# A mask by 16-bit products on TensorE, unread products in its waits, and maxima and keys one unit later

## The chip, the cores and the metric

The kernel runs on all eight cores of one Trainium2 chip, two cores to each of four sequences. The time is that of the slowest core, in device microseconds; before the change it is 534.44 us, the median of three runs (534.24 to 535.04).

## What is computed

A model of two layers on four sequences of 1024 rows and 128 channels. The change lies in the first layer's banded attention with 16 heads of 8 channels: blocks of 128 queries look at their own and the previous block of keys, and each query r sees the keys r+1 to r+128 of these 256.

```python
def _swa(xn, Wqkv, bqkv, Wp, bp):           # H = 16 heads, E = 8, W = 128
    q, k, v = heads of xn @ Wqkv + bqkv
    ...                                     # kc, vc: previous block and own block
    scores = jnp.einsum('bhnre,bhnse->bhnrs', qb, kc) / np.float32(np.sqrt(E))
    r = jnp.arange(W)[:, None]
    s = jnp.arange(2 * W)[None, :]
    band = (s >= r + 1) & (s <= r + W)
    ...                                     # the first block has no previous one
    scores = jnp.where(mask[None, None], scores, jnp.float32(-1e+30))
    attn = jax.nn.softmax(scores, axis=-1)
    out = jnp.einsum('bhnrs,bhnse->bhnre', attn, vc)
    ...
xn = _ln(x, g1, b1)
attn_out = _swa(xn, Wqkv_a, bqkv_a, Wp_a, bp_a)
ssm_out = _linattn(xn, Wqkv_s, bqkv_s, Wo_s, bo_s)
mixed = (attn_out + ssm_out) @ Wo + bo
```

A causal linear attention stands beside it, then come a gated feed-forward part and an MLP. The second layer is an attention with 16 heads of 64 channels and a feed-forward part whose operands are rounded to four bits.

## The kernel before

Every core computes the whole first layer of its sequence and, of the second, every other block of queries. Its 1024 rows are eight tiles of 128.

The engines each have their own program, and semaphores join them. The order around the change is written out by hand. **Setup**: VectorE centers and scales x (`center`, `scale_xn`, `scale_xa`), GpSimd takes the powers for it (`rstd`), TensorE transposes xa (`transpose_tiles`, product line L1236) and makes queries, keys and features (`wide`). SyncE then issues 48 transfers (`stack`, L421) which lay the high and the low halves of queries and keys side by side in groups of rows, in two chunks: chunk 0 for the first 256 positions, chunk 1 for the others. TensorE goes on with the values `v0`, `v1`, the transposed keys `ktok` and the chunk products `kv` of the linear attention. `filled`, `by_v` and `by_a` count what TensorE filled and what VectorE and ScalarE drained; `begin(name)` waits until the job before it on the same pair of PSUM banks is drained.

**The banded part** has 32 units (`NU`), four to a block of 128 queries. Unit k is a quarter of the heads. Per unit TensorE makes

- scores (`unit_scores`, S): 4 products of 32 rows, queries by keys. VectorE (`unit_max`, L996 to L1000) overwrites the part outside the band and takes the negated maximum of each row.
- keys (`unit_keys`, T): the same scores transposed, with the maxima added by a product with ones, 12 products of 32 rows. ScalarE takes the exponential (L683). GpSimd then clears the two triangles outside the band with two `affine_select` (L536, L538), and counts in `win_cut`.
- values (`unit_values`, V): 8 products of 128 rows by 32 columns, recorded as 16, summed over the four units of a block in the upper pair of banks.

Once a block VectorE splits the maxima in two halves (`split_max`, L1012 and L1013), TensorE transposes them (`transpose_max`, M, L1314) and ScalarE copies them to `negm` (L670). In round k TensorE issues S(k), T(k-6), in every fourth round from k = 4 on M(k/4 - 1), and V(k-8). S, T and M take the three lower pairs of PSUM banks in turn, in the order that `ring_order` writes out (`ring_free` waits until the user three places back is drained). `beside_window` puts small steps of the linear attention beside it on VectorE, among them in round 4 the masking of kv (L971).

The constant `MASK_ON_PE` is already in the code and is False: where it is True, the mask is added to the transposed scores by a product of an identity (`ident_b`) and a 16-bit band of -1e30 (`band_b`), and no select runs on GpSimd.

All products stand at line L1215 (`mm`), whatever calls it, and transposes at the line of their call. The rows tell them apart by tiles: kst,qst is S; negm,ones_r and qst,kst are T; probs with work, linT or sumT is V; cst,probs at L1314 is M. An f32 product is recorded as two.

Of the kernel before, what the change touches and what calls it, by code (L numbers as in the profile page):

```python
# [24 lines left out]
BF16 = mybir.dt.bfloat16  # L25
# [7 lines left out]
P = 128  # L33
# [66 lines left out]

NU = 4 * T


# [9 lines left out]
def ring_order():  # L113

    out = []
    for k in range(NU + 8):
        if k < NU:
            out.append(("S", k))
        if 0 <= k - 6 < NU:
            out.append(("T", k - 6))  # L120
        if k % 4 == 0 and 4 <= k <= NU:
            out.append(("M", k // 4 - 1))
    return out
# [18 lines left out]
NSET = 5  # L142
MASK_ON_PE = False


def program(nc, x, head_w, wv_t, wo_t, wtab, vtab, rtab, ctab, w_gate, w_up, w_down, out):


    with ExitStack() as ctx:
        def sb(name, shape, dt=F32):  # L150
            return ctx.enter_context(nc.sbuf_tensor(name, shape, dt))

        def sem(name):
            return ctx.enter_context(nc.semaphore(name))

        def sig(name, per_seq, before=0):
            return Signal(sem(name), per_seq, before)
# [51 lines left out]
        wmax = sb("wmax", [P, 2, 4, 4])  # L209
        ones_r = sb("ones_r", [P, P], F32R)  # L210
        red = sb("red", [P, P])
        poke = sb("poke", [P, 4])
# [104 lines left out]
        feat = sig("features", 3)  # L317
        state_step = sig("state_step", T - 2)
        stack_zero = sem("stack_zeroed")
        aug_set = sem("vaug_set")  # L320
# [139 lines left out]
        @block.gpsimd  # L460
        def _(pool):
            pool.memset(mhalf[:, :], -0.5).then_inc(pool_const, 1)
            pool.memset(ones[:, :], 1.0).then_inc(pool_const, 1)
# [154 lines left out]
        def _(act):  # L618
# [14 lines left out]
            for b in range(NB):  # L633
# [31 lines left out]

                for k in range(NU + 8):
                    if k % 4 == 0 and 4 <= k <= NU:
                        n = k // 4 - 1
                        act.wait_ge(*max_tr(b, n + 1))
                        act.activation(negm[n % 2][:, :, :].rearrange("p g q -> p (g q)"), unit_psum("M", n)[:, 0, :],  # L670
                                       ACT.Copy).then_inc(max_in.sem, 1)
                    i = k - 6
                    if 0 <= i < NU:
                        act.wait_ge(*win_st(b, i + 1))
                        if i >= 4:
                            act.wait_ge(*win_pv(b, i - 3))
                        S = unit_psum("T", i)[:, :, :].rearrange("p b (g h q) -> p (b g) h q", g=2, h=2)
                        p = pt[i % 4]
                        if i < 4:
                            act.activation(p[:, :, 1, :], S[:, :, 1, :], ACT.Exp, scale=WIN_SCALE)\  # L680
                               .then_inc(win_exp.sem, 1)
                        else:
                            act.activation(p[:, :, :, :].rearrange("p a h q -> p (a h q)"),  # L683
                                           S.rearrange("p a h q -> p (a h q)"), ACT.Exp, scale=WIN_SCALE)\
                               .then_inc(win_exp.sem, 1)
                    if k >= 11 and (k - 11) % 4 == 0 and (k - 11) // 4 < T - 1:
                        evac_num((k - 11) // 4 )
                evac_num(T - 1)
# [152 lines left out]
        def _(dve):  # L841
# [86 lines left out]
            for b in range(NB):  # L928
# [23 lines left out]
                for k in range(2):  # L952
# [4 lines left out]
                    for u in range(4):  # L957
                        for gi in range(2):
# [5 lines left out]
                    dve.tensor_tensor(val[:, 4 * k:4 * k + 4, :], m[:, :, C:2 * C],  # L964
                                      bcm(row[:, R_BV + C:R_BV + 2 * C], 4), ALU.add).then_inc(by_v.sem, 1)
                def beside_window(s):

                    if s == 4:

                        full("kv")  # L970
                        dve.tensor_tensor(tmp[:, 0:T - 1, :], jtiles("kv")[:, 0:T - 1, :],  # L971
                                          bcm(cst[:, C_BLK:C_BLK + P], T - 1), ALU.mult).then_inc(by_v.sem, 1)
                    if s == 5:
# [239 lines left out]
        def _(pe):  # L1213
            def mm(o, lhsT, rhs, start=True, stop=True, **kw):
                return pe.matmul(o, lhsT, rhs, start=start, stop=stop, **kw)  # L1215


            pe.wait_ge(loaded, 16 * 4)
            pe.wait_ge(pool_const, 4)
            pe.wait_ge(abs_sums, 2)  # L1220
            mm(bank(7)[:, 0:2], ones[:, :], rsum[:, :]).then_inc(set_pe, 1)

            for b in range(NB):
# [39 lines left out]

                begin("ktok")
                pe.wait_ge(*feat(b, 1))
                for t in range(T):
                    ins = pe.transpose(jtiles("ktok")[:, t, :], kf[:, t * P:(t + 1) * P], ident)
                end(ins)
                begin("kv")
                drained(pe, b, "ktok")  # L1270
                drained(pe, b, "v1")
                for n in range(T - 1):
                    ins = mm(jtiles("kv")[:, n, :], ktok[:, n, :], val[:, n, :])
                end(ins)

                pe.wait_ge(set_a, 3)

# [91 lines left out]

                for k in range(NU + 8):  # L1370
                    if k < NU:
                        unit_scores(k)
                    if 0 <= k - 6 < NU:
                        unit_keys(k - 6)
                    if k % 4 == 0 and 4 <= k <= NU:
                        transpose_max(k // 4 - 1)
                    if 0 <= k - 8 < NU:
                        unit_values(k - 8)
                for h in range(2):
# [344 lines left out]
```

## Time and profile before

| | us |
|---|---|
| median of three runs | 534.44 |
| the profiled execution | 534.31 |
| its span, core 4, the slowest | 532.5 |
| spans of all cores | 526.0 to 532.5 |
| TensorE busy (share of the span) | 424.2 (80%) |
| VectorE | 304.9 (57%) |
| ScalarE | 231.7 (44%) |
| GpSimd | 224.6 (42%) |

The granted clock is a share of TensorE's 2.4 GHz: 1.00 is 2.4 GHz and 0.50 is 1.2 GHz. In the groups of rows a duration is that of one instruction or of a merged row of several; those of products include the time until their results are out, which the next product overlaps. From one weight load (PEld) to the next kind of weight load is the time that a kind holds the engine.

### The profile page before, as it was taken

The page shows a single profiled execution, that of the slowest core. Times are in us where ns is not written, and L with a number is a line of the kernel's source. Part 1 is how long each engine was busy: PE and PEld are TensorE (multiplying, and loading weights), DVE is VectorE, ACT ScalarE, POOL GpSimd, SP SyncE. Part 2 cuts the span into 40 slices and gives each one's busy share as a digit, 9 for nine tenths or more (in the row PEclk, how much of TensorE's full clock was granted, in tenths as well). Part 3 has the DMA queues.
Part 4 walks back from the last instruction along what each step waited for, and adds up shares of the span by engine and source line. Part 5 has one row for each costly group of instructions (what it writes and reads, how often), then busy time and mean ns, then how long its engine had stood idle before and what let it go on. Part 6 is the DMA issues. An engine that isn't in the chain of part 4 may idle for free.

```text
span 532.5 us, 7259 instructions; the slowest of 8 cores (526.0 to 532.5 us)
## 1 busy us (share of the span) xinstructions
PE 424.2 (80%) x2827; PEld 315.4 (59%) x2827; DVE 304.9 (57%) x519; ACT 231.7 (44%) x414; POOL 224.6 (42%) x183
## 2 busy tenths in 40 slices
PE   0484699999998754458893679998999899999986
PEld 0253477777875211015763557886877678777875
DVE  3266675444306666773857247675666666766653
ACT  0260233333442212105331246666677776765563
POOL 6670033443450100002794994098000796598000
PEclk9995555555558776568898599999999999999999
DMA  7014300000009000000000000000000000000000
GB/s 209 15 41 114 84 1 2 2 1 1 2 6 234 0 0 1 0 0 1 1 1 0 0 0 2 1 0 1 1 1 1 0 1 1 1 1 1 1 1 21
DMA packets 6130, 10.01 MB, mean 19 GB/s; under 512 B 1296, under 2 KB 4432, under 8 KB 5712
## 3 DMA queue, kind: packets, MB, share of 16 engines
q1 hardware_dynamic: 5520, 8.34, 6.1%
q10 hardware_dynamic: 576, 1.20, 0.7%
q8 instruction: 23, 0.38, 0.3%
q14 instruction: 11, 0.09, 0.1%
HBM read 6.13 MB, written 0.26 MB: 12 GB/s over the span
## 4 chain that ended last, share of the span: by engine, by line
PE 48%; DVE 25%; issue 12%; ACT 7%; POOL 6%; DMA 1%; DVEq 0%; ACTq 0%; POOLq 0%
PE pair L1215 39%; PE pair L1544 5%; DVE pair L999 4%; DVE wmax L1000 3%; DVE probs L1054 2%; ACT probs L748 1%; POOL fp_w L590 1%; DVE red L1060 1%; DMA xs<-x 1%; POOL st L476 1%; DVE tmp L866 1%; PE pair L1554 1%; ACT L748 1%; PE pair L1236 1%; ACT pt_hi L756 1%
## 5 line engine op out<-in xcount | busy, mean ns | idle before, releaser
L1157 DVE TENSOR_TENSOR pt_lo<-pair,pt_hi 128x512 fp32r<-128x512 f32 x80 | 53.8, 689 | 41.1 <-ACT pt_hi L756 41.1
L756 ACT ACTIVATE pt_hi<-pair 128x512 fp32r<-128x512 f32 x80 | 46.0, 596 | 50.9 <-PE pair L1544 50.9
L1140 DVE TENSOR_REDUCE nm<-pair 128x1 f32<-128x1024 f32 (+1 forms) x64 | 52.3, 817 | 12.1 <-PE pair L1215 12.1
L748 ACT ACTIVATE probs<-pair,nm 128x1024 f32<-128x1024 f32 (+1 forms) x64 | 50.7, 792 | 8.5 <-DVE nm L1140 8.4
L1215 PE MATMUL pair<-pt_hi,vhl 128*128 128x256 f32 (+2 forms) x128 | 49.6, 404 | 2.6 <-DVE pt_lo L1157 2.6
L1215 PE MATMUL pair<-x_hi,y_hi 128*128 128x512 f32 x96 | 41.6, 433 | 9.9 <-DVE y_lo L1134 5.4
L574 POOL TENSOR_TENSOR fp_a<-fp_a,qsc 128x704 f32<-128x704 f32 (+2 forms) x4 | 5.9, 1485 | 96.8 <-DVE qsc L890 55.0
L1544 PE MATMUL pair<-cst,probs 128*128 128x128 f32 x320 | 45.4, 272 | 0.9 <-DVE hh L1177 0.9
L683 ACT ACTIVATE probs<-pair 128x1024 f32<-128x1024 f32 x28 | 28.6, 1022 | 37.0 <-PE pair L1215 37.0
L590 POOL TENSOR_SCALAR fp_w<-fp_a 128x704 f32<-128x704 f32 (+2 forms) x20 | 43.2, 2159 | 1.8
L999 DVE COPY_PREDICATED pair<-cst,pair 128x512 f32<-128x512 int32 x28 | 19.4, 692 | 40.5 <-issue 40.4
L1215 PE MATMUL pair<-pt_lo,vhl 128*128 128x256 f32 (+2 forms) x128 | 40.7, 323 | 0.0
L536 POOL TENSOR_SCALAR_AFFINE_SELECT probs<-probs 128x512 f32<-128x512 f32 x28 | 17.8, 634 | 53.0 <-ACT probs L683 53.0
L1544 PEld LDWEIGHTS pair<-cst,probs 128*128 128x128 f32 x320 | 37.7, 140 | 2.2 <-issue 1.0
L1215 PE MATMUL pair<-x_hi,y_lo 128*128 128x512 f32 x96 | 34.7, 361 | 0.0
L1215 PE MATMUL pair<-x_lo,y_hi 128*128 128x512 f32 x96 | 34.7, 361 | 0.0
L1215 PEld LDWEIGHTS pair<-qst,kst 32*128 32x128 f32 x240 | 33.3, 327 | 0.0
L538 POOL TENSOR_SCALAR_AFFINE_SELECT probs<-probs 128x512 f32<-128x512 f32 x32 | 20.3, 634 | 30.4 <-ACT probs L680 30.4
L1215 PE MATMUL pair<-qst,kst 32*128 32x128 f32 x240 | 32.6, 361 | 0.0
L1215 PE MATMUL pair<-negm,ones_r 32*128 32x256 f32 (+1 forms) x128 | 31.4, 486 | 0.8 <-DVE wmax L1000 0.8
L1054 DVE TENSOR_TENSOR probs<-pair,cst 128x512 f32<-128x512 f32 x32 | 20.9, 673 | 16.0 <-PE pair L1215 16.0
L1215 PEld LDWEIGHTS pair<-pt_hi,vhl 128*128 128x128 f32 x128 | 24.4, 191 | 8.2 <-DVE pt_lo L1157 4.3
(265 smaller groups left out, 977.7 us busy)
## 6 DMA issues: line engine op xcount, KB each, us to landing
wts<-wtab SPq DMA_DIRECT2D x1, 1216.0 KB, 13.3
hw<-head_w SPq DMA_DIRECT2D x1, 1024.0 KB, 6.9
wo<-wo_t SPq DMA_DIRECT2D x2, 512.0 KB, 12.8
qst<-q_hi SPq DMA_DIRECT2D x8, 96.0 KB, 2.3
kst<-k_hi SPq DMA_DIRECT2D x8, 96.0 KB, 2.3
cst<-ctab ACTq DMA_DIRECT2D x1, 523.0 KB, 10.5
xs<-x SPq DMA_DIRECT2D x1, 512.0 KB, 7.1
wv<-wv_t SPq DMA_DIRECT2D x1, 512.0 KB, 10.0
```

What stands on the lines that cost most here:

```text
L536: pool.affine_select(p[:, :, 0, :], p[:, :, 0, :], pattern=[[0, 4], [-1, P]], base=-1, channel_multiplier=1, compare_op=ALU.is_ge, fill=ze ...
L538: pool.affine_select(p[:, :, 1, :], p[:, :, 1, :], pattern=[[0, 4], [1, P]], base=0, channel_multiplier=-1, compare_op=ALU.is_ge, fill=zer ...
L590: flink(pool.tensor_scalar((fz0 if n == 3 else fz1)[:, 0:size], fa_, op, None, ALU.is_gt))
L683: act.activation(p[:, :, :, :].rearrange("p a h q -> p (a h q)"), S.rearrange("p a h q -> p (a h q)"), ACT.Exp, scale=WIN_SCALE)\
L748: act.activation(pb[i % 2][:, P_AT[j]:P_AT[j] + WIDTH[j]], scores_of(j), ACT.Exp, bias=nm1[:, i % 2, j:j + 1], accum_out=dn1[:, i % 2, j:j ...
L756: act.activation(pt_hi[n % NPT][:, P:5 * P], t_bank(p, g), ACT.Copy).then_inc(t_hi, 1)
L999: link(dve.copy_predicated(S[:, :, P:2 * P], bcm(cst[:, C_JGT:C_JGT + P].bitcast(I32), 4), before))
L1054: dve.tensor_tensor(am[s % 8][:, :, :], bank(s % 4).rearrange("p (j r) -> p j r", j=GH), bcm(cst[:, C_KLE:C_KLE + P], GH), ALU.mult).then_ ...
L1140: dve.tensor_reduce(nm1[:, i % 2, j:j + 1], scores_of(j), X, ALU.max, negate=True).then_inc(s_max, 1)
L1157: dve.tensor_tensor(pt_lo[n % NPT][:, P:5 * P], t_bank(p, g), pt_hi[n % NPT][:, P:5 * P], ALU.subtract).then_inc(t_lo, 1)
L1215: return pe.matmul(o, lhsT, rhs, start=start, stop=stop, **kw)
L1544: ins = pe.transpose(t_bank(p, g)[:, at:at + P], pb[p % 2][:, P_AT[j] + kb * P:P_AT[j] + (kb + 1) * P], ident)
```

## The change

Four things are done.

- `MASK_ON_PE` becomes True. T gets, after its 12 products, two products of a 128 x 128 16-bit identity by 512 columns of the band (256 in the first block), and V waits for the exponential instead of GpSimd. GpSimd's loop is left with `mask_queries` alone.
- Unread products of a 16-bit tile of ones (`spin`, 128 x 256, set by GpSimd) by itself, 256 columns each, go into places where TensorE waits ahead of the banded part (`turn`): 32 when x has landed, 16 after the first and 16 after the second set of norms, 16 ahead of ktok, 16 ahead of kv, and 32 after kv is drained. They write banks that the next user overwrites.
- M is issued a round later: in rounds 5, 9, 13 and so on, T seven rounds behind S (`LAG`), V nine. On ScalarE the exponential of a round now comes ahead of the copy of the maxima.
- VectorE masks kv ahead of the units and no longer in round 4.

```diff
+LAG = 7
+def block_at(k):
+    return (k - 5) // 4 if k % 4 == 1 and 5 <= k <= NU + 1 else None
...
 def ring_order():
-    for k in range(NU + 8):
+    for k in range(NU + LAG):
         if k < NU:
             out.append(("S", k))
-        if 0 <= k - 6 < NU:
-            out.append(("T", k - 6))
-        if k % 4 == 0 and 4 <= k <= NU:
-            out.append(("M", k // 4 - 1))
+        if 0 <= k - LAG < NU:
+            out.append(("T", k - LAG))
+        if block_at(k) is not None:
+            out.append(("M", block_at(k)))
...
-MASK_ON_PE = False
+MASK_ON_PE = True
...
+        spin = sb("spin", [P, 2 * P], BF16)
+            pool.memset(spin[:, :], 1.0).then_inc(spin_set, 1)
...
@@ ScalarE @@
-                for k in range(NU + 8):
-                    if k % 4 == 0 and 4 <= k <= NU:
-                        n = k // 4 - 1
-                        act.wait_ge(*max_tr(b, n + 1))
-                        act.activation(negm[n % 2][:, :, :].rearrange("p g q -> p (g q)"), unit_psum("M", n)[:, 0, :],
-                                       ACT.Copy).then_inc(max_in.sem, 1)
-                    i = k - 6
+                for k in range(NU + LAG + 2):
+                    i = k - LAG
...
+                    n = block_at(k)
+                    if n is not None:
+                        act.wait_ge(*max_tr(b, n + 1))
+                        act.activation(negm[n % 2][:, :, :].rearrange("p g q -> p (g q)"), unit_psum("M", n)[:, 0, :],
+                                       ACT.Copy).then_inc(max_in.sem, 1)
+                    done = k - LAG - 5
...
@@ VectorE @@
+                full("kv")
+                dve.tensor_tensor(tmp[:, 0:T - 1, :], jtiles("kv")[:, 0:T - 1, :],
+                                  bcm(cst[:, C_BLK:C_BLK + P], T - 1), ALU.mult).then_inc(by_v.sem, 1)
+
                 def beside_window(s):
 
-                    if s == 4:
-
-                        full("kv")
...
@@ TensorE @@
+            def turn(n, o, start=True):
+
+                for _ in range(n):
+                    mm(o, spin[:, 0:P], spin[:, 0:o.shape[1]], start=start, skip_group_check=True)
+
+            pe.wait_ge(spin_set, 1)
+            pe.wait_ge(*x_in(0, 16))
+            turn(32, bank(6)[:, 0:2 * P])
+            pe.wait_ge(*stat_in(0, 1))
+            turn(16, bank(6)[:, 0:2 * P])
...
             mm(bank(7)[:, 0:2], ones[:, :], rsum[:, :]).then_inc(set_pe, 1)
+            pe.wait_ge(*stat_in(0, 2))
+            turn(16, bank(6)[:, 0:2 * P])
...
                 begin("ktok")
+                turn(16, jflat("ktok")[:, 0:2 * P])
                 pe.wait_ge(*feat(b, 1))
...
                 begin("kv")
+                turn(16, jflat("kv")[:, 0:2 * P])
                 drained(pe, b, "ktok")
...
+                drained(pe, b, "kv")
+                turn(32, bank(6)[:, 0:2 * P])
                 pe.wait_ge(set_a, 3)
...
-                for k in range(NU + 8):
+                for k in range(NU + LAG + 2):
                     if k < NU:
                         unit_scores(k)
-                    if 0 <= k - 6 < NU:
-                        unit_keys(k - 6)
-                    if k % 4 == 0 and 4 <= k <= NU:
-                        transpose_max(k // 4 - 1)
-                    if 0 <= k - 8 < NU:
-                        unit_values(k - 8)
+                    if 0 <= k - LAG < NU:
+                        unit_keys(k - LAG)
+                    if block_at(k) is not None:
+                        transpose_max(block_at(k))
+                    if 0 <= k - LAG - 2 < NU:
+                        unit_values(k - LAG - 2)
```

## Rows read from the trace of the kernel before

**Rows 1.** The page, TensorE's granted clock in 40 slices, in tenths.
```profile
PEclk9995555555558776568898599999999999999999
```

**Rows 2.** Stretches, core 4: busy us of PE, PEld, DVE, ACT, POOL; clock; DMA.
```profile
64.00:160.00 96.00, 90.99 (x940) 71.60 (x944) 38.20 (x90) 35.81 (x44) 38.48 (x61) 0.50 0.01 3
160.00:165.00 5.00, 5.00 (x30) 4.10 (x23) 2.35 (x12) 0.38 (x1) 0.00 (x0) 0.51 0.96 301
165.00:170.00 5.00, 5.00 (x29) 2.92 (x28) 3.50 (x12) 2.03 (x2) 0.82 (x1) 1.00 0.97 212
```

**Rows 3.** Timeline, core 4, steady part: start, us, engine, line, operation, count, idle before.
```profile
95.01 0.50 PEld L1215 LDWEIGHTS pair<-kst,qst 32*128 32x128 f32 x4 [0.38 <-issue]
...
95.40 0.33 PEld L1215 LDWEIGHTS pair<-negm,ones_r 32*128 32x128 f32 x2
...
96.59 0.69 DVE L1000 TENSOR_REDUCE wmax<-pair 128x4 f32<-128x512 f32 x1
96.91 0.63 PEld L1215 LDWEIGHTS pair<-probs,linT 128*32 128x32 f32 x16
...
97.04 1.02 ACT L683 ACTIVATE probs<-pair 128x1024 f32<-128x1024 f32 x1 [1.89 <-PE pair L1215]
97.92 0.50 PEld L1215 LDWEIGHTS pair<-kst,qst 32*128 32x128 f32 x4 [0.38 <-issue]
...
103.55 1.08 PE L1314 MATMUL pair<-cst,probs 128*128 128x128 f32 x4 [0.75 <-DVE probs L1013]
104.56 0.63 PEld L1215 LDWEIGHTS pair<-probs,work 128*32 128x32 f32 x16 [0.33 <-issue]
```

**Rows 4.** Tile of the 16-bit causal mask, core 4: shortest, median, longest ns.
```profile
L1215 PE MATMUL pair<-causal_b,ident_b x64: 282/283/437, 307.4 to 511.3; 128*128 128x256 bf16 x64
```

**Rows 5.** Groups by shape, core 4, 320 to 532 us: count, busy us, mean ns.
```profile
L1215 PE MATMUL pair<-x_lo,y_hi 128*128 128x512 f32 x60 | 23.6, 393 | 0.0
```

**Rows 6.** Timeline, core 4: first scores; transposes of the numerators.
```profile
46.38 1.11 PE L1215 MATMUL pair<-kst,qst 32*128 32x128 f32 x12
...
160.54 3.68 PE L1386 MATMUL pair<-cst,num 128*128 128x128 f32 x16
```

**Rows 7.** Timeline, core 0: first scores.
```profile
46.79 0.66 PE L1215 MATMUL pair<-kst,qst 32*128 32x128 f32 x12
```

**Rows 8.** Timeline, core 5: transposes of the numerators.
```profile
158.54 2.00 PE L1386 MATMUL pair<-cst,num 128*128 128x128 f32 x16
```

**Rows 9.** Stretches of the tile probs alone, core 5 (values and transposes of maxima).
```profile
141.58:145.00 3.42, 2.11 (x20) 1.29 (x20) 0.00 (x0) 1.02 (x1) 0.71 (x2) 0.50 0.00 0
155.24:158.65 3.41, 2.82 (x48) 1.78 (x40) 0.00 (x0) 0.95 (x1) 1.22 (x2) 0.50 0.67 228
```

**Rows 10.** The stretch behind it, core 5, all instructions.
```profile
158.65:162.07 3.42, 3.42 (x20) 2.49 (x21) 2.26 (x12) 0.38 (x1) 0.00 (x0) 1.00 1.08 331
```

**Rows 11.** Two stretches, core 0, all instructions.
```profile
46.76:50.17 3.41, 1.20 (x19) 0.89 (x18) 2.83 (x8) 0.00 (x0) 0.00 (x0) 1.00 0.48 127
50.17:53.58 3.41, 0.69 (x4) 0.39 (x4) 3.31 (x8) 0.00 (x0) 0.00 (x0) 0.50 0.61 157
```

**Rows 12.** Timeline, core 4: setup, and the scores of unit 8.
```profile
26.07 0.34 PEld L1215 LDWEIGHTS pair<-xaT,wts 128*128 128x128 f32 x1 [0.52 <-issue]
...
28.37 5.02 SPq L421 DMA_DIRECT2D qst<-q_hi  x8
...
29.38 0.19 PEld L1215 LDWEIGHTS pair<-xaT,wts 128*128 128x128 f32 x1 [0.24 <-issue]
...
42.30 0.68 DVE L964 TENSOR_TENSOR val<-pair,row 128x512 f32<-128x512 f32 x1
...
43.12 3.33 PE L1215 MATMUL pair<-val,work 128*128 128x128 f32 x14 [4.50 <-DVE val L964]
...
54.15 1.08 DVE L971 TENSOR_TENSOR tmp<-pair,cst 128x896 f32<-128x896 f32 x1
...
61.84 0.80 PE L1215 MATMUL pair<-kst,qst 32*128 32x256 f32 x4 [1.42 <-DMA kst<-k_lo]
```

More of the change, by code:

```diff
@@ L318, in program @@
         state_step = sig("state_step", T - 2)
+        spin_set = sem("spin_set")
         stack_zero = sem("stack_zeroed")
@@ L685, in _ @@
                                .then_inc(win_exp.sem, 1)
-                    if k >= 11 and (k - 11) % 4 == 0 and (k - 11) // 4 < T - 1:
-                        evac_num((k - 11) // 4 )
+                    n = block_at(k)
[4 more added lines that the diff above has]
+                    done = k - LAG - 5
+                    if done >= 0 and done % 4 == 0 and done // 4 < T - 1:
+                        evac_num(done // 4)
                 evac_num(T - 1)
@@ L965, in _ @@
                                       bcm(row[:, R_BV + C:R_BV + 2 * C], 4), ALU.add).then_inc(by_v.sem, 1)
+                full("kv")
+                dve.tensor_tensor(tmp[:, 0:T - 1, :], jtiles("kv")[:, 0:T - 1, :],
+                                  bcm(cst[:, C_BLK:C_BLK + P], T - 1), ALU.mult).then_inc(by_v.sem, 1)
                 def beside_window(s):
-                    if s == 4:
-                        full("kv")
-                        dve.tensor_tensor(tmp[:, 0:T - 1, :], jtiles("kv")[:, 0:T - 1, :],
-                                          bcm(cst[:, C_BLK:C_BLK + P], T - 1), ALU.mult).then_inc(by_v.sem, 1)
                     if s == 5:
```

## The prediction

> **What bounds the kernel now.** I read first the page's slices: TensorE's granted clock stands at half from the fourth slice on and comes back for good only in the last third [rows 1]. Slices are averages, so the table of stretches comes next: on the slowest core, TensorE is busy 91.0 of the 96 us from 64 to 160 us, all at a granted clock of 0.50, while VectorE has 38.2, ScalarE 35.8 and GpSimd 38.5 [rows 2]. That is the banded part, and it is bound by TensorE at 1.2 GHz. Nothing else is within a factor of two, so what matters is how much TensorE is given per unit and at which clock.
>
> The timeline then gives the price of a unit by what TensorE issues, from one weight load to the next at half clock [rows 3]: scores 0.39 us (95.01 to 95.40), keys (the transposed scores, with the subtracted maxima) 1.51 us (to 96.91), values 1.01 us (to 97.92), together 2.91 us. Once per block of four units the transposes of the maxima add 1.01 us (103.55 to 104.56), and ahead of them TensorE stands idle 0.75 us for VectorE's split, which is queued behind the maximum of the unit just issued.
>
> I call S(8) the scores of unit 8, at 61.84 us, the first that wait for the last stacked keys to land [rows 12]; the banded part ends at 160.54 us, where the transposes of the numerators begin [rows 6]. That is 98.7 us. By pieces: 24 scores x 0.39, 30 keys x 1.51, 32 values x 1.01, 7 transposes x 1.01 and 7 idles x 0.75 give 9.4 + 45.3 + 32.3 + 7.1 + 5.3 = 99.4 us. The pieces hold to 1%.
>
> **The change, part by part.** *Mask by a product.* GpSimd's two selects per unit go. They were not in the way in the steady part, since the values of a unit are issued two units behind its keys. In their place TensorE gets two 16-bit products of 512 columns per unit. No such row exists, so I bound it: at full clock the 256-column 16-bit causal product lasts 283 ns [rows 4] and a 512-column product of the rounded type 393 ns [rows 5]. The 110 ns between them are 256 columns, 0.43 ns each, as different types hardly matter there; the rest is latency that a stream hides. So 1024 columns cost 0.44 us at full and 0.87 us at half clock. The lower end is the same, the upper one is two whole records of 393 ns, 0.79 us at full clock; I take 0.44, because all other streams in [rows 3] overlap their latencies.
>
> *Maxima one unit later.* VectorE's split of a block is then long done when TensorE comes to it, so the 0.75 us go, 5.3 us in seven blocks. Nothing new gets queued behind a wait: on ScalarE the exponential now goes ahead of the copy of the maxima, and the keys that need this copy stay two units behind it (unit 4n+5 against 4n+7). *Keys seven behind* moves the keys of unit 1 past S(8), so 31 keys and not 30 follow it, and one more round has keys without scores. No DMA is moved.
>
> *Everything at half clock* would then be 9.4 + 31 x (1.51 + 0.87) + 32.3 + 7.1 + 1.2 (last exponential ahead of the last values, 1.02 long, and its wait) = 123.8 us against 98.7: 25 us more.
>
> *At full clock*, how much shorter do the old pieces get? Sixteen transposes of the numerators take 3.68 us at half (core 4) and 2.00 us at full clock (core 5), a factor of 0.54; twelve products of the first scores take 1.11 us at half and 0.66 on core 0, whose clock rose under them, 0.59 [rows 6 to 8]. I take 0.55, with 0.50 and 0.60 as ends. A unit costs 2.91 x 0.55 + 0.44 = 2.04 us. After S(8): 0.55 x (9.4 + 46.8 + 32.3 + 7.1) = 52.6, plus 31 x 0.44 = 13.6, plus 1.2, is 67.4 us, 31.3 us less than now (36 and 26.5 at the ends). Who is next late? From a unit's scores to the end of its maximum pass 2.27 us (95.01 to 97.28), of which 0.39 is the issue of scores and halves; the keys that reuse its banks are issued a unit later, behind the next scores. That asks for about 1.9 us per unit, just below 2.04. ScalarE needs 1.02 + a quarter of its copies.
>
> **When does the clock rise?** This decides the sign. On core 5, from 141.58 to 145.00, TensorE had 2.11 us of values and transposes with keys around them, and the clock stayed at 0.50; in 155.24 to 158.65, with values alone for 2.82 us, it was still 0.50, and right behind that it was 1.00 [rows 9, 10]. So what brings it is products over all rows, one behind the other, and not a busy row. Keys and scores use 32 rows at a time, and in the present order keys on one side and an idle TensorE on the other part the values and the transposes from others of their kind. In the new one the parts over all rows lie together once a block: two masks (0.87), the transposes (1.01, no idle ahead any more) and values (1.01) follow each other directly, 2.89 us, as long as core 5's 2.82. A block at half clock is 4 x (2.91 + 0.87) + 1.01 = 16.1 us, at full clock 4 x 2.04 + 0.55 = 8.7 us, so each block before the rise costs 7.4 us. Not every such run need do it: the products of kv, 3.33 us over all rows, brought the clock up on core 0 but not on core 4, by the first scores behind them [rows 6, 7, 12]. I expect hit and miss, and take 1.5 blocks for the slowest of eight cores: 11 us. Once up it should stay: TensorE has no idle stretch then, while core 0 lost its clock after the first scores, with TensorE busy 1.20 us between 46.76 and 50.17 [rows 11].
>
> The page "TensorE: Matmul & The Clock Gate" of the Trainium skill (part 4, PE-mode transpose) says that transposes do not count as activity for the gate as matmuls do. By that rule the transposes would add nothing to the run, 1.9 us would be left of 2.89, and the whole would go by the rival of half clock below. The trace speaks against it: core 4's granted clock was 0.51 over 160 to 165 us, where those 16 transposes lie, and 1.00 from 165 on [rows 2].
>
> **Ahead of the banded part.** The first unread products run while TensorE waits for x and its norms, so the projections find full clock: a record of 512 columns is issued every 0.86 us at first and every 0.43 us after 28.4 us [rows 12]. The four of the queries save 1.7 us and the transposes ahead about 0.9. SyncE issues its 48 stack transfers one behind the other from 28.37 us on, the last of them is what releases S(8), and so it lands 2.6 us earlier. Against this stand 16 products behind the last values' drain (42.98 us now, some 3 earlier then) and 32 behind that of kv. At 0.21 us each on a cold engine, 0.11 on a warm one: 40.0 + 3.4 + 3.0 (kv, 3.33 now, part of it warm) + 1.2 (VectorE's masking of kv, 1.08, now ahead of the units) + 3.4 = 51.0 us for the first scores, against 46.38 [rows 6, 12]. The maxima pace the first units, so the way to S(8), some 12 us without the wait for stacks, hardly shortens: 62 to 63 us, 1 later than 61.84. Bounds: 2.6 earlier (warm, hidden) to 5 later (all cold).
>
> **Behind it** the numerators' transposes start warm, 3.68 to 2.00, and the first denominators' products too: 2.2 us together. GpSimd's masked queries come early and have no one waiting.
>
> **Sum.** Profiled 534.3 (the span 532.5 and 1.8 around it; the median is 534.4): - 31.3 + 11 + 1 - 2.2 = 512.8, so **512**.
>
> **Rivals.** (1) *Clock stays at half*, since nothing here shows that a mask product counts like a value product: 534.3 + 25 + 1 to 5 = 560 to 564, without the gain behind. For it: 96 us at half clock in a busy engine; against it: core 5. It is decided in the first blocks: if the run of masks, transposes and values has not raised the clock by the third, later ones, which are alike, will not. It is the one that ends slower. (2) *Up and down again, or late on one core*: the slowest core has half of the banded part at half clock: a mean of 67.4 and 123.8 is 95.6, so 534.3 - 3 + 1 - 1 = 531, with 520 where only a third is. (3) *The chain of maxima becomes the bound*: at 2.4 us a unit, if the maximum's 2.27 us do not shrink, 24 units x 0.36 us = 9 us more, 521. That is in the range of the likeliest. (4) *Unread products do not help*, so the projections stay cold and the first scores come late: + 5, also inside.
>
> **How the numbers follow.** Clock up within about three blocks and kept (with 3 and 4 in it), 495 to 526: 0.70. Rival 2, 520 to 536: 0.12. Rival 1: 0.16. Anything else: 0.02. The range, 494 to 536, leaves rival 1 out. It reaches from 534.3 - 36 - 2.2 - 2.6, no block lost, to rival 2's upper end. A measurement of this kernel can tell about 0.2%, 1.1 us, from no change. Faster by more: 0.81 (the likeliest and most of rival 2), within: 0.02, slower: 0.17.
>
> **What would show it.** Right: granted clock 1.00 over most of the banded part; a unit of about 2.04 us there; no idle of TensorE ahead of the maxima's transposes; first scores near 51 and S(8) near 62.5 us; the end of the banded part near 139 us. Wrong: 0.50 throughout with 3.8 us per unit; a clock that toggles; or TensorE idle at full clock ahead of the keys, with VectorE's maximum named.

## The result, and the profile after

| us | before | after |
|---|---|---|
| median (lowest to highest) | 534.74 (534.24 to 543.25, 4 runs) | 516.76 (509.87 to 522.27, 4 runs) |
| ratio, 95% interval | | 0.9602 (0.9556 to 0.9647) |
| profiled execution, its span | 534.31, 532.5 (core 4) | 522.27, 520.4 (core 6) |
| spans of all cores | 526.0 to 532.5 | 499.5 to 520.4 |

The kernel became 4.0% faster, 18 us by the medians. Medians are over all runs, while the ratios leave out executions in which some cores are held up at a lower granted clock, and the profiled execution of after is one of those, with stretches at 0.81 on its cores 6 and 7.

The page of after, busy tenths of TensorE and its granted clock on core 6 [rows 1]:

```profile
PE   3797799999996744478882879998999899999986
...
PEclk9987555578888565668995699999999999999999
```

The stretches show it better. Core 0 of after, the same columns as [rows 2]:

```profile
64.00:80.00 16.00, 16.00 (x143) 10.19 (x146) 11.50 (x24) 6.22 (x9) 0.00 (x0) 0.50 0.00 1
80.00:85.00 5.00, 5.00 (x85) 3.54 (x85) 3.12 (x8) 2.05 (x2) 0.00 (x0) 0.93 0.02 3
85.00:130.00 45.00, 45.00 (x730) 30.30 (x728) 23.25 (x57) 25.88 (x33) 0.00 (x0) 1.00 0.01 2
```

Core 6, the slowest:

```profile
96.00:108.00 12.00, 12.00 (x126) 7.53 (x118) 4.42 (x11) 4.71 (x6) 0.00 (x0) 0.50 0.01 2
108.00:114.00 6.00, 6.00 (x86) 3.94 (x86) 3.53 (x9) 2.05 (x2) 0.00 (x0) 0.79 0.01 3
114.00:149.00 35.00, 35.00 (x506) 23.03 (x508) 11.23 (x28) 17.93 (x22) 0.00 (x0) 0.81 0.02 4
```

TensorE has no idle time in either, and GpSimd nothing to do. The clock rises at 80.7 us on core 0 and at 108.4 on core 6. The banded part, from the first scores to the transposes of the numerators, is read off the same rows on every core:

| core | first scores | clock rises | end | length |
|---|---|---|---|---|
| before, all | 43.6 to 46.8 | never | 158.2 to 160.7 | 113.6 to 114.9 |
| after, 0, 1, 4, 5 | 49.7 to 50.3 | 80.7 to 81.4 | 133.3 to 133.9 | 83.5 to 83.7 |
| after, 2 | 48.59 | 93.7 | 138.2 | 89.6 |
| after, 3 | 51.98 | 97.6 | 141.8 | 89.8 |
| after, 7 (to 0.81) | 49.90 | 79.6 | 140.3 | 90.4 |
| after, 6 (to 0.81) | 48.36 | 108.4 | 149.3 | 100.9 |

Where it rises can be seen in the weight loads. Timeline of core 6, TensorE's weight loads alone, half clock [rows 3]:

```profile
96.64 0.29 PEld L1224 LDWEIGHTS pair<-kst,qst 32*128 32x128 f32 x2 [0.38 <-issue]
96.66 0.29 PEld L1224 LDWEIGHTS pair<-negm,ones_r 32*128 32x128 f32 x2
...
98.13 0.13 PEld L1224 LDWEIGHTS pair<-band_b,ident_b 128*128 128x128 bf16 x2
99.10 0.63 PEld L1224 LDWEIGHTS pair<-probs,linT 128*32 128x32 f32 x16 [0.84 <-issue]
100.11 0.28 PEld L1224 LDWEIGHTS pair<-kst,qst 32*128 32x128 f32 x2 [0.38 <-issue]
...
105.07 0.13 PEld L1224 LDWEIGHTS pair<-band_b,ident_b 128*128 128x128 bf16 x2
105.47 0.23 PEld L1339 LDWEIGHTS pair<-cst,probs 128*128 128x128 f32 x1 [0.28 <-issue]
...
106.88 0.63 PEld L1224 LDWEIGHTS pair<-probs,work 128*32 128x32 f32 x16 [0.33 <-issue]
107.90 0.28 PEld L1224 LDWEIGHTS pair<-kst,qst 32*128 32x128 f32 x2 [0.38 <-issue]
```

From 105.07 to 107.90, 2.83 us, masks, transposes and values follow each other, all over 128 rows, and 0.5 us later the clock is up. Core 0 has the same from 76.91 to 79.74 and core 2 from 90.52 to 93.35. On all eight cores the rise lies at such a stretch, between 0.3 us ahead of its end (core 7) and 1.3 us behind it (core 5). In the other three rounds of a block there are 1.98 us of masks and values (98.13 to 100.11). From 75 us on the eight cores have, at half clock, 12 of the long stretches, and 8 of them bring the rise; they have 12 of the short ones, and none does.

The first two rows show what I had not counted: scores and keys are loaded 0.02 us apart. Together they hold the engine for 1.49 us (96.64 to 98.13), not for 0.39 + 1.51 = 1.90 as in [rows 3]. The masks take 0.97, the values 1.01, and a unit 3.47 us.

Core 0 of after at full clock:

```profile
93.47 0.11 PEld L1224 LDWEIGHTS pair<-band_b,ident_b 128*128 128x128 bf16 x2
94.01 0.38 PEld L1224 LDWEIGHTS pair<-probs,sumT 128*32 128x32 f32 x16 [0.42 <-issue]
94.58 0.18 PEld L1224 LDWEIGHTS pair<-kst,qst 32*128 32x128 f32 x2 [0.20 <-issue]
...
95.43 0.11 PEld L1224 LDWEIGHTS pair<-band_b,ident_b 128*128 128x128 bf16 x2
95.66 0.57 PEld L1339 LDWEIGHTS pair<-cst,probs 128*128 128x128 f32 x4
96.41 0.38 PEld L1224 LDWEIGHTS pair<-probs,work 128*32 128x32 f32 x16 [0.17 <-issue]
```

Masks 0.54, values 0.57, scores and keys 0.85, together 1.96 us, and no wait for VectorE ahead of the maxima's transposes. From exponential to exponential a unit is 1.96 to 2.00 us, one with the maxima 2.56: 8.5 us a block, against 3 x 3.47 + 4.32 = 14.7 at half clock. So each block more before the rise costs 6.2 us: just the distance between 83.5 and 89.7. At 0.81 a unit takes 2.26 us, and 41 us of that (core 6) cost 5 us more: 89.7 + 6.2 + 5 is core 6's 100.9.

Ahead of the banded part, timeline of core 0 [rows 12]:

```profile
22.58 0.19 PEld L1224 LDWEIGHTS pair<-xaT,wts 128*128 128x128 f32 x1 [0.24 <-issue]
23.01 0.19 PEld L1224 LDWEIGHTS pair<-xaT,wts 128*128 128x128 f32 x1 [0.24 <-issue]
...
25.27 5.03 SPq L429 DMA_DIRECT2D qst<-q_hi  x8
...
44.95 1.09 DVE L977 TENSOR_TENSOR tmp<-pair,cst 128x896 f32<-128x896 f32 x1 [5.19 <-PE pair L1224]
...
46.10 3.67 PE L1224 MATMUL pair<-spin 128*128 128x256 bf16 x32 [1.19 <-DVE tmp L977]
...
49.69 0.66 PE L1224 MATMUL pair<-kst,qst 32*128 32x128 f32 x12
...
60.89 0.80 PE L1224 MATMUL pair<-kst,qst 32*128 32x256 f32 x4
```

The projections run at full clock from 22 us on (0.43 us apart), the stacks start 3.1 us earlier, and 3.67 us of unread products stand between kv's masking and the first scores.

Behind it, the numerators' transposes, by tile, core 0: shortest, median and longest ns, first and last time [rows 6, 8]:

```profile
L1411 PE MATMUL pair<-cst,num x16: 272/273/331, 133.3 to 135.0; 128*128 128x128 f32 x16
```

They start at full clock; on core 6, at 0.81, their median is 306 ns.

### The profile page after: what moved, and what is told of

Its sections match the earlier page's. It is cut to its first block, busy times and chain, and to the rows that moved or that the text cites. A ratio compares the mean times of both kernels' runs of the same rounds, so it can differ in the third digit from the quotient of the medians.

```text
span 520.4 us, 7583 instructions; the slowest of 8 cores (499.5 to 520.4 us)
## 1 busy us (share of the span) xinstructions
PE 432.8 (83%) x3019; PEld 309.3 (59%) x3019; DVE 302.9 (58%) x519; ACT 231.7 (45%) x414; POOL 189.3 (36%) x124
## 4 chain that ended last, share of the span: by engine, by line
PE 56%; DVE 18%; POOL 12%; ACT 7%; issue 5%; DMA 1%; POOLq 0%; DVEq 0%; ACTq 0%
PE pair L1224 48%; PE pair L1569 4%; POOL fp_w L599 3%; DVE probs L1063 2%; POOL fp_y L597 2%; DMA xs<-x 1%; ACT probs L758 1%; DVE red L1069 1%; POOL st L485 1%; DVE tmp L876 1%; PE pair L1339 1%; POOL fp_z L593 1%; ACT L758 1%; PE pair L1579 1%; POOL fp_z L591 1%
## 5 line engine op out<-in xcount | busy, mean ns | idle before, releaser
L534 POOL TENSOR_TENSOR x<-work,cst 128x512 f32<-128x512 f32 x3 | 3.1, 1040 | 125.6 <-PE pair L1224 125.6
L1224 PE MATMUL pair<-negm,ones_r 32*128 32x256 f32 (+1 forms) x128 | 29.6, 452 | 0.7 <-DVE wmax L1009 0.7
L1224 PE MATMUL pair<-qst,kst 32*128 32x128 f32 x240 | 27.9, 309 | 0.0
L1224 PEld LDWEIGHTS pair<-x_hi,y_hi 128*128 128x128 f32 x96 | 18.4, 191 | 15.5 <-ACT probs L758 5.3
L1224 PEld LDWEIGHTS pair<-qst,kst 32*128 32x128 f32 x240 | 27.4, 266 | 0.0
```

## The experiments

Times are medians of all runs of a kernel, ratios are against the kernel before. "Without turns" is the kernel after with `for _ in range(0)` in `turn`.

**Mask back on GpSimd.** After, with one constant changed.

```diff
-MASK_ON_PE = True
+MASK_ON_PE = False
```

> All of the change but the mask product: GpSimd selects again, everything else as changed. The theory (the run of two mask products, transposes and values brings the clock up): the granted clock stays 0.50 through the banded part, keys and scores of a unit take 1.49 us together as they now use different row groups, so a unit takes 2.5 us and the banded part from unit 8 on some 87 us instead of 98.7; the whole 519 to 525 us. The rival (unread products and the tighter order bring the clock up without masks): a unit near 1.6 us, the whole under 505 us.

523.63 us (523.51 to 524.74), ratio 0.9814 (0.9785 to 0.9842). The stretch on core 0, columns as above:

```profile
64.00:144.00 80.00, 79.63 (x902) 61.55 (x902) 38.25 (x90) 36.14 (x44) 40.59 (x60) 0.50 0.01 2
```

Its weight loads around the transposes of the maxima:

```profile
97.75 0.71 PEld L1339 LDWEIGHTS pair<-cst,probs 128*128 128x128 f32 x4
98.80 0.63 PEld L1224 LDWEIGHTS pair<-probs,work 128*32 128x32 f32 x16 [0.33 <-issue]
99.81 0.29 PEld L1224 LDWEIGHTS pair<-kst,qst 32*128 32x128 f32 x2 [0.38 <-issue]
```

This is as the theory had it. Without the mask products the run over all rows is 2.06 us, and all eight cores stay at 0.50 from 57 us to the end of the banded part, though TensorE is busy 99.5% of it. Even so it is 97.8 us long and not 114: a unit is 2.50 us instead of 2.91. So part of the gain has nothing to do with the clock.

**Keys six behind again.** After, and later without turns.

```diff
-LAG = 7
+LAG = 6
```

> The changed kernel with keys six units behind instead of seven. The theory (an odd distance puts the scores and the keys of a round on different groups of rows, so the scores hide under the keys): at half clock a unit goes back from 3.47 to some 3.85 us, at full clock from 1.96 to 2.15, the whole is 6 to 12 us slower than the changed kernel (mean near 524). The rival (the distance only sets the order of waits, as the prediction has it): unit and time unchanged within 2 us.

> No unread products, keys six units behind instead of seven. The theory (an odd distance lets the scores hide under the keys): 0.4 us a unit more at half clock, 0.2 at full, about 8 us more than 511.6 us, 517 to 523 us. The rival (it only looked slower for the lower granted clock that ran under it): 509 to 514 us.

With turns 537.0 us (519.9 to 542.1), no ratio; without turns 532.28 (523.55 to 532.97), ratio 0.9951 (0.9934 to 0.9967). Both are slower than was expected (near 524, and 517 to 523). Weight loads of core 0 without turns, half clock:

```profile
71.16 0.50 PEld L1224 LDWEIGHTS pair<-kst,qst 32*128 32x128 f32 x4 [0.38 <-issue]
71.54 0.33 PEld L1224 LDWEIGHTS pair<-negm,ones_r 32*128 32x128 f32 x2
...
73.05 0.13 PEld L1224 LDWEIGHTS pair<-band_b,ident_b 128*128 128x128 bf16 x2
74.02 0.20 PEld L1224 LDWEIGHTS pair<-probs,sumT 128*32 128x32 f32 x8 [0.83 <-issue]
```

Scores and keys are 0.38 us apart again and hold the engine 1.89 us. The unit is 3.88 us at half and 2.17 at full clock, against 3.47 and 1.96 to 2.00. In the code, unit u uses rows 0 to 63 where u is even and 64 to 127 where it is odd (`unit_pairs`); six units apart both kinds use the same rows, seven apart they don't. No other distance was run, so that it is the rows is argued from the code and the loads. The clock also rises later without turns, at 83 us on two cores and at 98 to 132 on the others, which the expectation had left out.

**No unread products.**

```diff
             def turn(n, o, start=True):
 
-                for _ in range(n):
+                for _ in range(0):
```

> The changed kernel without any unread product. The theory (they warm only the projections; the clock of the banded part comes up by the masks): the clock still rises in the second or third block behind the first scores, projections at half clock, queries' high part 2.9 us later, first scores near 46 us, unit 8 at the landing of the stacks near 61.8 us; the whole within 5 us of the changed kernel. The rival (they are what brings the clock up): 0.50 through the banded part, 545 to 550 us.

511.58 us (509.1 to 512.73), ratio 0.9581 (0.9535 to 0.9627), which overlaps that of after. First scores at 45.1 to 48.3 us, the clock up at 78 to 81 (six cores) or 93 to 94 us. The unread products ahead of the banded part win nothing.

**Only the first three sets of them.** After, without the 16 ahead of ktok, the 16 ahead of kv and the 32 behind it.

> The kernel after with the first three sets of unread products only (32, 16 and 16, ahead of the projections); those ahead of ktok, ahead of kv and behind it are left out. Theory (the early sets shorten the projections, the later ones only delay the first scores, by some 1.5 to 3 us): first scores at 44 to 46 us, a little before the kernel without any unread products (45.1 to 48.3), and a time 1 to 3 us below that kernel's 511.6, so 508 to 511. Rival (unread products cost elsewhere what they give, for example by a granted clock of 0.81 behind them): 512 to 520, with stretches at 0.81 on some core. Either way the clock rises in the banded part at the same places as without any, near 79 us, since nothing is changed there.

515.97 us (507.16 to 532.84), ratio 0.9528 (0.9486 to 0.9569). First scores at 43.5 to 46.5 us, some 5 earlier than in after (48.4 to 52.0): the three later sets delay them and bring no earlier rise: it is at 75 to 78 us on five cores here and at 91 to 92 on three, ahead of after's 80 to 108. Whether the first three are worth a microsecond these runs don't settle, since the intervals of this kernel and the one without any overlap.

**Zeros in place of ones.**

```diff
-            pool.memset(spin[:, :], 1.0).then_inc(spin_set, 1)
+            pool.memset(spin[:, :], 0.0).then_inc(spin_set, 1)
```

> The kernel after, with the tile of the unread products set to zeros in place of ones: as many products, at the same places, of the same shape. In the profiled run of the kernel after, cores 6 and 7 had stretches at a granted clock of 0.81 and the whole had a median of 516.8; without unread products none had 0.81 and the median was 511.6. Theory (what counts is the activity of the engine, not its data): as the kernel after, 514 to 522, with 0.81 on some core in some runs, and full clock under the projections as there. Rival (products of zeros don't count as activity, or draw less, so 0.81 stays away): 509 to 513 with clocks of 0.50 and 1.00 only; if they don't count, the projections' records of 512 columns stay 0.86 us apart at 25 us.

515.74 us (509.52 to 523.22), ratio 0.9586 (0.9547 to 0.9624): as after. The clock was 1.00 from 25 to 50 us on cores 0 and 6, so products of zeros raise it like others. Its profile has no stretch at 0.81, but its slower runs lie as high as those of after, so on 0.81 it settles nothing.

**Maxima back in their old round.** Without turns.

```diff
-    return (k - 5) // 4 if k % 4 == 1 and 5 <= k <= NU + 1 else None
+    return k // 4 - 1 if k % 4 == 0 and 4 <= k <= NU else None
```

> No unread products, and the transposes of the maxima back in the rounds divisible by four, where they wait for VectorE's split; else as changed. The theory (the run of masks, transposes and values has to be direct, and the wait costs more at full clock): TensorE idle some 1 us a block ahead of the transposes, the clock comes up later or not at all; the whole 520 to 545 us. The rival (the masks bring the clock up by themselves): the same clock and 5 to 8 us more than 511.6 us, 517 to 520 us.

535.65 us (530.0 to 547.2), ratio 1.0191 (1.0142 to 1.0239). By the medians that is as long as the kernel before, by the ratio 2% longer; either way the whole gain is gone. Units are as in after, 3.47 and 2.00 us; one with the maxima is 4.75 and 3.53 instead of 4.32 and 2.56. That is 3 us in seven blocks at half clock, 7 at full. The rest of the 24 us to the kernel without turns (511.6) is the clock: it rises at 91 to 92 us on cores 4, 5 and 6, 106 to 109 on cores 0, 1 and 7, and 122 and 137 on cores 2 and 3. Masks, transposes and values still follow each other there, for 3.2 us on core 4 (88.20 to 91.38), with a wait of 0.19 us for VectorE ahead of the transposes. Every rise lies at the end of such a stretch, but core 3 passes four of them before its own. What else decides stays open.

**The mask alone.** Before, with `MASK_ON_PE = True`.

> The kernel before with the mask on TensorE as its only change. The theory (scores and keys of a round on the same rows, transposes behind a wait): a unit at half clock 2.91 + 0.96 = 3.87 us; with the clock at 0.50 all through, 534.3 + 31 = 565 us, which is the prediction's rival of half clock. The rival (masks and values of neighbouring units are enough): the clock comes up late, the whole 525 to 550 us.

541.83 us (530.18 to 550.1, 11 runs), ratio 0.9988 (0.9949 to 1.0028). The unit is 3.88 us at half and 2.17 at full clock, a block with its maxima 16.6 and 11.0. The 565 us of the theory did not come, the rival's late rise did: the clock rises at 79 to 147 us depending on the core, each time at the end of masks, transposes and values, and cores 1, 3, 5 and 6 lost it again at 114 to 129. At full clock TensorE waits beside its maxima there: core 1, in the block ahead of its fall, 0.75 us ahead of the transposes and 0.59 ahead of the next keys. Alone the mask wins nothing.

**Holding the clock.** Two kernels put unread products behind the scores of the first rounds, where TensorE waits for VectorE's maxima; the first has all the others of after too, with 6 in place of 8 and 18 in place of 20.

```diff
                     if k < NU:
                         unit_scores(k)
+                    if 2 <= k < 9 or k == 5:
+                        for _ in range(20 if k == 5 else 8):
+                            mm(bank(6)[:, 0:2 * P], spin[:, 0:P], spin[:, :], skip_group_check=True)
```

> The changed kernel with 6 more unread products after the scores of rounds 2 to 8, and 12 more in round 5, in TensorE's waits for the maxima, into the bank that the first values overwrite. The theory (what is left of the half clock is the stretch from the first units to the first run that raises it): the clock stays up from the first scores on, the banded part ends near 128 us on all cores, the whole 495 to 505 us, and its executions scatter less. The rival (the clock falls all the same, in the first keys or later): as the changed kernel, 508 to 518 us.

> The changed kernel without its unread products, but with 8 after the scores of rounds 2 to 8 and 20 in round 5. The theory (it is the stretch of the first units that has to be full; what runs ahead of it is of no use to the banded part): the clock is up by the first keys on most cores, the banded part ends near 128 us, the whole 498 to 508 us, below the 511.6 us without any. The rival (too much unread work is what brings the lower granted clock of 0.81 on some cores): as the variant with all of them and these, near 518 us.

The first: 518.36 us (509.94 to 524.46), no ratio, where 495 to 505 had been expected. Cores 2, 3 and 7 kept 1.00 and had a banded part of 79.1 us; the others fell to 0.50 at 69 to 74 us and had 85.2 to 94.4, cores 0 and 1 of them with stretches at 0.81. The second, without turns: **507.11 us** (506.2 to 507.6), ratio 0.9478 (0.9463 to 0.9492), clear of after and of the kernel without any unread products. Its banded parts are 82.1 to 90.0 us, and five cores lost the clock at 62 to 76 us for a time. Core 1, one of them, stretches:

```profile
70.00:75.00 5.00, 3.48 (x59) 2.74 (x54) 4.89 (x8) 2.61 (x4) 0.00 (x0) 1.00 0.02 3
75.00:80.00 5.00, 5.00 (x58) 2.95 (x54) 3.06 (x7) 1.70 (x2) 0.00 (x0) 0.56 0.00 0
```

The first weight load after the gap:

```profile
74.30 0.18 PEld L1224 LDWEIGHTS pair<-kst,qst 32*128 32x128 f32 x2 [1.79 <-DVE wmax L1009]
```

TensorE at full clock is ahead of VectorE here and waits 1.79 us for a maximum, and at 75.6 us the clock falls. Cores 0, 5 and 7 have the same wait and keep theirs.

**A longer hold.** Without turns, `if 2 <= k < 13` with 8 products each. Those of the rounds from 9 on write over the sums of the first block's values, so that part of the output is another; the work of the engines is the same.

> No other unread products; 8 of them behind the scores of each of the rounds 2 to 12, where the kernel with the short hold has 8 in rounds 2 to 8 (20 in round 5). There the clock stood at 1.00 from 55 to 60 us on, and on cores 1 and 3 fell at 70 to 75 us, in a stretch in which TensorE was idle for a third and VectorE busy 4.9 of 5 us, and came back after 90. Theory (full clock was lost there only because TensorE, faster than VectorE's maxima, had gaps): all eight cores keep 1.00 from 60 us to the end of the banded part, the slowest part falls from 90 to about 82 us, and the time goes from 507.1 to 500 to 504 us, with the ones in rounds 9 to 12 costing 0.9 us a round at most where the engine isn't idle. Rival (the four further rounds pay 0.9 us each at full clock on every core, and gaps are not what loses the clock): 508 to 512, the same two or three cores falling back to 0.50 at 70 us.

511.81 us (508.68 to 533.08), ratio 0.9563 (0.9536 to 0.9591). Six cores kept 1.00, with 84.5 to 85.6 us. Cores 0 and 6 lost it and had 98.6. Core 0, the product at the gap:

```profile
60.80 0.79 PE L1224 MATMUL pair<-kst,qst 32*128 32x256 f32 x4 [1.96 <-DMA kst<-k_lo]
```

Its stretches:

```profile
55.00:60.00 5.00, 3.83 (x35) 2.63 (x34) 3.09 (x8) 1.20 (x2) 0.00 (x0) 1.00 0.60 154
60.00:65.00 5.00, 4.21 (x24) 2.70 (x24) 1.86 (x6) 0.00 (x0) 0.00 (x0) 0.54 0.03 9
```

Both theories hold in part: the further products cost (84.5 us and more where the clock stays, 82.1 and more with the short hold), and on the two cores another gap, the wait for the stacked keys ahead of S(8), stands where the clock falls (60.4 us).

**Both gaps closed.** The short hold, with zeros, and 16 more products in the two gaps; those of round 13 add zeros to an open sum.

```diff
+                    if k in (7, 13):
+                        for _ in range(16):
+                            mm(bank(6 if k == 7 else 7)[:, 0:2 * P], spin[:, 0:P], spin[:, :], start=(k == 7),
+                               skip_group_check=True)
```

> The short hold (8 unread products behind the scores of rounds 2 to 8, 20 in round 5), now of zeros, and 16 more in two places: at the end of round 7, where TensorE otherwise waits for the stacked keys ahead of the scores of unit 8, and at the end of round 13, added as zeros to the open sum behind the first values of block 1, where it waits for VectorE's maximum ahead of the scores of unit 14. With the short hold core 3 lost 1.00 at 69.6 us after idles of 1.17 and 0.50 us from 60.6 on, core 1 right behind an idle of 1.79 us ahead of unit 14; with the long hold core 0 lost it behind an idle of 1.96 us ahead of unit 8. Theory (these two gaps are what loses the clock): all eight cores keep 1.00 from 60 us to the end of the banded part, 81 to 84 us long on each against 82 to 90 with the short hold, and 500 to 505 us. Rival (the clock is lost at other places as well, or 16 products are longer than the gaps and add 1.7 us each): one or more cores at 0.50 for 10 us or more behind 70 us, and 506 to 512.

**503.81 us** (499.9 to 509.55, 6 runs), ratio 0.9364 (0.9289 to 0.9439), the best of all and clear of the short hold's. Core 3, weight loads:

```profile
60.70 1.74 PEld L1224 LDWEIGHTS pair<-spin 128*128 128x128 bf16 x16
62.64 0.30 PEld L1224 LDWEIGHTS pair<-kst,qst 32*128 32x128 f32 x4 [0.21 <-issue]
...
75.15 1.64 PEld L1224 LDWEIGHTS pair<-spin 128*128 128x128 bf16 x16 [0.20 <-issue]
77.00 0.18 PEld L1224 LDWEIGHTS pair<-kst,qst 32*128 32x128 f32 x2 [0.21 <-issue]
```

Core 4, stretches:

```profile
60.00:129.00 69.00, 68.44 (x1065) 46.67 (x1062) 39.19 (x92) 36.26 (x46) 0.00 (x0) 1.00 0.01 3
...
300.00:400.00 100.00, 97.25 (x529) 80.44 (x528) 59.45 (x94) 65.80 (x131) 34.42 (x25) 0.83 0.00 1
```

Both waits, up to 1.9 us with the short hold, are down to 0.2 on core 3 (the longest left on any core is 0.98 us ahead of S(8), on core 0), the clock is 1.00 on all eight cores from 56 us at the latest to the end of the banded part, and that is 82.6 to 84.1 us long, as the theory had it. The slowest cores of the profiled execution, 4 and 5 with spans of 505.1 and 505.5 us, lost their time later, at 0.83 on the mean over 300 to 400 us; the other six are at 495.9 to 499.2.

## Why the prediction was right, and where it wasn't

512 us was predicted in a range of 494 to 536, and 516.76 came. The steps, one by one:

- **The bound.** Right. TensorE is busy nearly all through the banded part before and after, and its clock and its work set the length.
- **Keys seven behind.** This step failed. It was read as an order alone, "moves the keys of unit 1 past S(8)". In fact it puts scores and keys of a round on different rows of the array, where they overlap: 1.49 us for both instead of 1.89. The unit forecast, 3.78 us at half clock, is that of the kernel with six (3.88); after has 3.47. With the mask on GpSimd this and the idle of the maxima bring the banded part from 114 to 97.8 us at an unchanged clock. So 16 of the 24 to 31 us that the banded part lost at full clock (114 to 89.7 or 83.5) are not the clock's, and the forecast had only the 5.3 us of the idles there. The Trainium skill, "TensorE: Matmul & The Clock Gate", Part 3, says that a weight load overlaps a product in flight only where the row groups differ; the trace agrees, with 0.02 us between the two loads at seven and 0.38 at six.
- **The mask's price.** 0.44 us forecast at full and 0.87 at half clock; 0.54 and 0.97 measured. The term was 0.10 us too small at either clock, 3 us in 31 units. At full clock this and the overlap nearly cancel (2.04 forecast, 1.96 to 2.00 measured), which is luck.
- **The maxima's idle.** Right: none is left at full clock. Its value was put too low, as the maxima back in their round show: there it costs 1.0 us a block at full clock, and far more by a late rise of the clock.
- **What brings the clock.** Right in place. All rises of after lie at masks, transposes and values in a row (2.83 us measured, 2.89 forecast), and so does, from 70 us on, the first rise on each of the 40 cores of the kernels without turns, with the first three sets only, with zeros, with the maxima back and with the mask alone (0.4 us ahead of its end to 1.3 behind it); with the mask off there is none. Rounds without transposes have 1.98 us of masks and values, three times a block, and never a rise, which speaks for the transposes being part of it. By the rule weighed in the prediction, of the Trainium skill, "TensorE: Matmul & The Clock Gate", Part 4 (PE-mode transpose), that transposes don't count, the longer stretches should do no better than the short ones; the traces don't agree. The row it was read from was less like the new order than the prediction has it: core 5's values were not all one behind the other, for TensorE waited there for GpSimd (timeline of the kernel before, core 5):

```profile
157.53 1.08 PE L1215 MATMUL pair<-probs,sumT 128*32 128x128 f32 x16 [0.56 <-POOL probs L538]
```

  That 2.89 and 2.82 us came out so close is therefore chance. No run varies the rows of a product alone, so that it is the rows, and not the kind of product, is argued.
- **When.** S(8) was at 60.89 us and the rise at 80.7 on core 0: 1.3 blocks of 14.7 us, 1.5 forecast. It was 2.3 on cores 2 and 3 and 3.3 on core 6, so for the slowest of eight 1.5 was too few. A block cost 6.2 us, not 7.4. The product for core 6 is 20 us instead of 11, and 5 more came from the clock of 0.81, which no rival had.
- **It stays up.** Right on all eight cores of after, from the rise to the end of the banded part.
- **Ahead of it.** First scores on core 0 at 49.69 us (51.0 forecast), S(8) at 60.89 (62 to 63). It no longer waits for a transfer: TensorE's last wait ahead of it is the one for VectorE's split, 2.29 us up to 57.44. Rival 4, that unread products don't help, was half right: they do make the projections fast, and lose as much ahead of the first scores.
- **Behind it.** The numerators' transposes run at full clock, 273 ns each on core 0, but from the end of the banded part to the end of the span the median core takes 369.7 us, and 368.9 before. The 2.2 us did not reach the end.
- **The sum.** Core 6: 48.36 + 100.9 + 371.1 = 520.4 us; core 0: 49.69 + 83.6 + 366.2 = 499.5. The forecast, 511 on this scale, lies between them, near core 3 (509.6). Errors of both signs met in it.
- **Rivals.** Half clock all through did not come, though one step away it does (mask on GpSimd). Rival 2, half of the banded part at half clock on the slowest core, describes core 6 best: 60 of its 101 us lie before the rise. Rival 3, the chain of maxima, did not bind in the steady part, but in the kernels that hold the clock VectorE's maxima are what TensorE waits for in the first blocks (1.79 us).

## What to carry to other kernels

Where an engine is always busy and its clock still stands at half, look at which products follow each other, not at the busy share: work added can shorten the time (30 us of mask products at half clock, and the kernel is 4.0% faster with them and 1.9% without), and one small step in another round can undo it. Check which rows of the array neighbouring products use before a change of order is costed at nothing. And put unread products into the waits of the stretch whose clock they are to hold, found one by one in the idle times, not ahead of it.

## What the runs showed of the hardware that was not expected

- A busy TensorE need not raise its clock: with the mask off it was busy 79.63 of 80 us, with scores and keys over 32 rows and 1.01 us of values over 128 in each unit of 2.50, and 0.50 was granted throughout.
- A third level of the granted clock, 0.81, always on a pair of cores (6 and 7 in after, 4 and 5 in the last kernel, 0 and 1 with the mask off and in the first of the two holds), for 48 to 142 us in all; a unit takes 2.26 us instead of 1.96. The Trainium skill, "TensorE: Matmul & The Clock Gate", Part 1, tells of a limiter that takes a whole die to 13/16 of the clock, which is 0.81. The level agrees; that it is the whole die does not, as core 7 of after had 0.81 from 85 to 140 us, and cores 4 and 5 stood at 0.99 on the mean over 80 to 140 us and had no 0.81 in the whole execution. What sets it off stayed open.
- At full clock idles of 1.79 us (core 1 of the short hold) and 1.96 us (core 0 of the long one) stood at a fall to 0.50, while core 0 of the short hold had one of 1.78 us and kept its clock, as cores 5 and 7 did with 1.79: the same gap can go either way, so it is better closed.
